# A fused Mamba and SDF kernel: two products with B made on ScalarE in transposed form and turned back on TensorE, and half of a GpSimd product made on VectorE

**Profiler page.** The page is one execution under the profiler, slowest core; times in us unless marked ns, Lnnn a source line. Parts: engine busy times, 40 slices in busy tenths (PEclk is TensorE's granted clock), DMA queues, the critical chain, the costliest instruction groups (busy, mean ns, idle before and its releaser), DMA issues. The chain is left out here.

```text
span 2173.1 us, 30108 instructions; the slowest of 8 cores (2159.3 to 2173.1 us)
## 1 busy us (share of the span) xinstructions
PE 1744.8 (80%) x10680; PEld 525.9 (24%) x10680; DVE 2023.1 (93%) x1717; ACT 1539.3 (71%) x2283; POOL 1613.5 (74%) x434
## 2 busy tenths in 40 slices
PE   3677877777788878888878887777875699999997
PEld 1222222222222222222222222222221121222221
DVE  4599999999999999999999999999999698889995
ACT  1666676777767776667677677776774379999997
POOL 3399999999999999999999999999999500000000
PEclk9789898988877888777887788888775799999999
DMA  6656555566666665656555556666655411100001
GB/s 206 167 136 154 143 142 139 137 143 153 150 149 143 147 156 143 150 139 150 147 142 141 137 137 147 152 153 151 143 146 120 110 41 32 12 12 12 12 12 16
DMA packets 146724, 261.98 MB, mean 121 GB/s; under 512 B 21776, under 2 KB 22256, under 8 KB 146576
## 3 DMA queue, kind: packets, MB, share of 16 engines
q1 hardware_dynamic: 142208, 253.84, 47.8%
q0 software_dynamic: 3504, 5.89, 2.0%
q10 hardware_dynamic: 864, 0.34, 0.1%
HBM read 211.75 MB, written 48.23 MB: 120 GB/s over the span
## 5 line engine op out<-in xcount | busy, mean ns | idle before, releaser
L1074 POOL TENSOR_TENSOR arena<-arena 128x2048 f32<-128x2048 f32 x255 | 1060.4, 4173 | 45.8 <-DVE arena L1248 45.0
L928 ACT ACTIVATE ps<-arena,a_neg 128x512 f32<-128x512 f32 x512 | 347.2, 691 | 375.0 <-DVE arena L1248 374.0
L1257 DVE TENSOR_TENSOR_SCAN arena<-ps,carried,arena 128x512 f32<-128x512 f32 x512 | 612.6, 1257 | 0.0
L1248 DVE TENSOR_TENSOR_SCAN arena<-arena,carried,ps 128x512 f32<-128x512 f32 x508 | 607.3, 1256 | 0.0
L1088 POOL TENSOR_TENSOR arena<-arena 128x2048 f32<-128x2048 f32 x128 | 533.5, 4168 | 40.9 <-DMA arena<-du_d 40.9
L592 PE MATMUL ps<-arena,sel 128*32 128x512 f32 x2048 | 286.2, 665 | 89.6 <-ACT ps L901 44.1
L1103 POOL DMA_DIRECT2D out<-arena x16 | 13.9, 868 | 437.0 <-ACT arena L1026 437.0
L917 ACT ACTIVATE arena<-arena,a_neg 128x512 f32<-128x512 f32 x512 | 326.6, 709 | 4.9 <-DMA arena<-delta_d 4.5
L1228 DVE TENSOR_TENSOR ps<-ps,arena 128x1024 f32<-128x1024 f32 x254 | 297.0, 1214 | 11.7 <-PE ps L576 11.7
L1015 ACT ACTIVATE arena<-ps,b2t 128x1024 f32<-128x1024 f32 x256 | 272.1, 1119 | 32.3 <-PE ps L750 32.1
L1361 DVE SCALAR_TENSOR_TENSOR arena<-arena,neg_p 128x2048 f32<-128x2048 f32 x127 | 292.9, 2344 | 1.6 <-PE ps L750 1.6
(11 more groups left out here) (158 smaller groups left out, 1656.9 us busy)
## 6 DMA issues: line engine op xcount, KB each, us to landing
arena<-du_d SPq DMA_DIRECT2D x252, 256.0 KB, 5.1
arena<-delta_d SPq DMA_DIRECT2D x252, 256.0 KB, 6.2
arena<-c_d SPq DMA_DIRECT2D x256, 128.0 KB, 4.4
arena<-b_d SPq DMA_DIRECT2D x256, 64.0 KB, 2.6
delta_d<-arena SPq DMA_DIRECT2D x32, 512.0 KB, 4.7
du_d<-arena SPq DMA_DIRECT2D x32, 512.0 KB, 5.3
arena<-in_x SPq DMA_DIRECT2D x16, 512.0 KB, 19.3
xr<-in_x SPq DMA_DIRECT2D x32, 256.0 KB, 2.8
```

The costliest lines, as they stand in the source:

```text
L928: A(four[:, e, :], drep[:, 4 * half + e, :], ACT.Exp, scale=a_neg[:, 4 * half + e, g:g + 1]).then_inc(s_dAo, 1)
L1074: nc.gpsimd.tensor_tensor(hc[at % CR], H[at % HR], c, ALU.mult).then_inc(s_ch, 1)
L1248: V.tensor_tensor_scan(H[2 * at % HR][:, e, :], dA[at % DR][:, e, :], four[:, e, :], carried[:, m, e:e + 1], ALU.mult, ALU.add).then_inc(s ...
L1257: V.tensor_tensor_scan(H[(2 * at + 1) % HR][:, e, :], four[:, e, :], dBu[at % BR][:, e, :], carried[:, m, e:e + 1], ALU.mult, ALU.add).the ...
```

**Timings so far.**

| | us |
|---|---|
| time, median of 2 runs | 2170.49 (2167.84 to 2173.14) |
| the profiled execution's own time | 2175.14 |
| its span, slowest core (3) | 2173.1 |
| spans of the 8 cores | 2159.3 to 2173.1 |
| granted TensorE clock, mean by core | 0.855 to 0.892 |
| busy in the span: TensorE | 1744.8 (80%) |
| VectorE | 2023.1 (93%) |
| ScalarE | 1539.3 (71%) |
| GpSimd | 1613.5 (74%) |

**Computes.**

```python
def _mamba(xn, W_in, conv_w, conv_b, W_xproj, W_dt, b_dt, A_log, D, W_out):
    # xn: (B, L=16384, 128); d_inner 256, d_state 16
    xz = xn @ W_in.T
    xin, z = jnp.split(xz, 2, axis=-1)
    xc = causal_depthwise_conv4(xin) + conv_b
    u = silu(xc)
    dt, Bm, Cm = jnp.split(u @ W_xproj.T, [8, 24], axis=-1)
    delta = softplus(dt @ W_dt.T + b_dt)
    A = -jnp.exp(A_log)

    def step(h, xs):
        d_t, B_t, C_t, u_t = xs
        dA = jnp.exp(d_t[..., None] * A)
        h = dA * h + (d_t * u_t)[..., None] * B_t[:, None, :]
        y = jnp.einsum('bdn,bn->bd', h, C_t)
        return (h, y)
    ...
    y = ys + u * D
    return (y * silu(z)) @ W_out.T

x = x + L0(group_norm(x))      # layer norm, then _mamba over all 16384 positions
x = x + L1(group_norm(x))      # small per-pixel networks, then a sigmoid per depth
```

**Patch.** Units 4 to 6 of a tile take the states in the order 2, 1, 0 instead of 0, 1, 2, so that units 2 and 4 both use state group 2. For these two units (pairs 1 and 2) of tiles 1 to 31 the product is made in another way: TensorE transposes the 32 rows of B and all of delta u of the next tile into the PSUM bank `brep` (positions on partitions); ScalarE copies them to SBUF and makes the product as 16 activations of 128 x 256, in which B is the per-partition scale; TensorE turns each unit back with 16 transposes of 128 x 128 into `four`, in two parts of 8, where VectorE's scan reads it. Tile 0 keeps the old way. VectorE then makes two of four products of even units, and besides these the upper half (2 of 4 groups) of unit 5's product, with B spread once more by TensorE; GpSimd makes the lower half. The lists of TensorE, ScalarE and VectorE are reordered around this. Constants used only at the start or in the second layer share memory with the new buffers, and the scratch size of dynamic DMA is set to 1024.

```diff
+STATES_OF = (0, 1, 2, 3, 2, 1, 0, 3)
+TURNED = 2
+GROUPS_BY_PE = 3
+BY_COLUMNS = (1, 2)
+BLOCKS = L // P
...
-    return m // 4, m % 4
+    return m // 4, STATES_OF[m]
+
+
+def by_dve(n):
+
+    return [p for p in range(PAIRS) if n == 0 or p not in BY_COLUMNS]
+
+
+def spreads(n, p):
+
+    whole = 0 if n == 0 else PAIRS + (n - 1) * len(by_dve(1))
+    return whole + len([j for j in by_dve(n) if j < p])
...
+        turned = sb("turned", [P, BLOCKS, GROUPS, P])
+        du_t = sb("du_t", [P, BLOCKS, 2 * P])
+        b_t = [sb(f"b_t{i}", [P, BLOCKS * 4]) for i in range(2)]
...
             def replicate_b(n, p):
                 pe.wait_ge(s_rows, n + 1)
 
-                since(pe, s_p, 2 * (PAIRS * n + p))
+                since(pe, s_p, 2 * spreads(n, p))
                 if p == 0 and n == 0:
                     pe.wait_ge(s_sz, 1)
+                if p == 2:
+                    pe.wait_ge(s_dutc, 2 * (n + 1))
+                if p == 3:
+                    pe.wait_ge(s_pd, n + 1)
                 if p == 3 and real(n + 2):
                     pe.wait_ge(s_sz, 2 * (n + 2) + 1)
+                elif p == 3 and real(n + 1):
+                    pe.wait_ge(s_dutc, 2 * (n + 1))
                 _, g = unit(2 * p)
                 mm(brep, bsel[:, g, :], rows[n % 2], start=True, stop=True).then_inc(s_br, 1)
 
+            def turn_b(n):
+                pe.wait_ge(s_rows, n + 1)
+
+                pe.wait_ge(s_p, 2 * spreads(n - 1, 2 if n == 1 else 1))
+                for k in range(BLOCKS):
+                    m = nc.tensor.transpose(brep[:, 32 * k:32 * k + 32], rows[n % 2][B_ROW:B_ROW + 32, k * P:(k + 1) * P],
+                                            idn[B_ROW:B_ROW + 32, B_ROW:B_ROW + 32])
+                m.then_inc(s_bt, 1)
+
+            def turn_du(n, part):
+                pe.wait_ge(s_du, n + 1)
+
+                if part == 0:
+                    pe.wait_ge(s_btc, n)
+                else:
+                    pe.wait_ge(s_dutc, 2 * (n - 1) + 1)
+                for k in range(2):
+                    for h in range(2):
+                        at = (2 * part + k) * P
+                        m = nc.tensor.transpose(brep[:, 2 * P * k + h * P:2 * P * k + h * P + P], du[:, h, at:at + P], idn)
+                m.then_inc(s_dut, 1)
+
+            def turn_back(n, p, pair):
+                half, _ = unit(2 * p)
+                if (p, pair) == (BY_COLUMNS[0], 0):
+                    pe.wait_ge(s_q, n)
+
+                pe.wait_ge(s_scan, 4 * (UNITS * n + 2 * p - 1) + 2 * pair + 2)
+                for e in (2 * pair, 2 * pair + 1):
+                    for k in range(BLOCKS):
+                        m = nc.tensor.transpose(four[:, e, k * P:(k + 1) * P], turned[:, k, 4 * half + e, :], idn)
+                m.then_inc(s_t, 1)
+
+            def replicate_b_of_odd(n):
+                pe.wait_ge(s_rows, n + 1)
+
+                if real(n + 1):
+                    pe.wait_ge(s_dutc, 2 * (n + 1))
+                pe.wait_ge(s_p, 2 * spreads(n, 3))
+                _, g = unit(5)
+                mm(brep, bsel[:, g, :], rows[n % 2], start=True, stop=True).then_inc(s_bh, 1)
...
-                if real(i):
-                    replicate_b(i, 1)
+                    replicate_b(0, 1)
                 if real(i - 1):
                     add_states(i - 1, 6)
                     add_states(i - 1, 7)
+                if real(i + 1) and i > 0:
+                    turn_b(i + 1)
                 if real(i + 2):
                     center_it(i + 2)
-                if real(i + 2):
                     variance(i + 2)
-                if real(i):
-                    replicate_b(i, 2)
-                    open_sums(i, 0)
+                if i == 0:
+                    turn_b(1)
+                if i > 0:
+                    turn_back(i, 1, 0)
+                    turn_back(i, 1, 1)
+                if real(i + 1):
+                    turn_du(i + 1, 0)
+                open_sums(i, 0)
                 if real(i - 1):
                     project_out(i - 1)
                 if real(i + 2):
                     conv(i + 2, 1)
-                if real(i):
-                    add_states(i, 0)
-                    add_states(i, 1)
-
+                if real(i + 1):
+                    turn_du(i + 1, 1)
+                if i == 0:
+                    replicate_b(0, 2)
+                if i > 0:
+                    turn_back(i, 2, 0)
+                add_states(i, 0)
+                if i > 0:
+                    turn_back(i, 2, 1)
+                add_states(i, 1)
+                replicate_b_of_odd(i)
                 if real(i + 2):
                     conv(i + 2, 0)
                     z(i + 2, 0)
-                if real(i):
-                    add_states(i, 2)
-                    add_states(i, 3)
+                add_states(i, 2)
                 if real(i + 2):
                     z(i + 2, 1)
-                if real(i):
-                    replicate_b(i, 3)
+                replicate_b(i, 3)
+                add_states(i, 3)
 
                 if real(i + 2):
                     c_dt_b(i + 2)
-                if real(i):
-                    open_sums(i, 1)
+                open_sums(i, 1)
                 if real(i + 2):
                     step_size(i + 2)
-                if i >= 0 and real(i + 1):
+                if real(i + 1):
                     replicate_b(i + 1, 0)
-                if real(i):
-                    add_states(i, 4)
-                    add_states(i, 5)
+                add_states(i, 4)
+                add_states(i, 5)
...
+            def keep_turned_b(n):
+                act.wait_ge(s_bt, n)
+                first = 4 * TURNED
+                A(b_t[n % 2][:, :].rearrange("p (k j) -> p k j", k=BLOCKS),
+                  brep[:, 0:32 * BLOCKS].rearrange("p (k r) -> p k r", k=BLOCKS)[:, :, first:first + 4], ACT.Copy).then_inc(s_btc, 1)
+
+            def keep_turned_du(n, part):
+                act.wait_ge(s_dut, 2 * (n - 1) + part + 1)
+
+                since(act, s_q, n - 1)
+                A(du_t[:, 2 * part:2 * part + 2, :], brep.rearrange("p (k d) -> p k d", k=2), ACT.Copy).then_inc(s_dutc, 1)
+
+            def times_b_by_columns(n, first, count):
+
+                if n > 0:
+                    if first == 0:
+                        act.wait_ge(s_btc, n)
+                        act.wait_ge(s_dutc, 2 * n)
+                        act.wait_ge(s_dve1, 5)
+                        since(act, s_t, 4 * (n - 1))
+                    for c in range(first, first + count):
+                        k, j = c // 4, c % 4
+                        a = A(turned[:, k, :, 32 * j:32 * j + 32], du_t[:, k, :].rearrange("p (e d) -> p e d", d=32), ACT.Copy, scale=b_t[n % 2][:, c:c + 1])
+                    if first + count == 4 * BLOCKS:
+                        a.then_inc(s_q, 1)
+
             def decay_odd(n, p):
                 half, g = unit(2 * p + 1)
                 for e in range(4):
 
                     act.wait_ge(s_scan, 4 * (UNITS * n + 2 * p) + e + 1)
                     A(four[:, e, :], drep[:, 4 * half + e, :], ACT.Exp, scale=a_neg[:, 4 * half + e, g:g + 1]).then_inc(s_dAo, 1)
+                    if p == 0:
+                        times_b_by_columns(n, 12 + e, 1)
+                    elif p >= 2 and real(n + 1):
+                        times_b_by_columns(n + 1, (0 if p == 2 else 6) + e, 1)
...
             def layer0(i):
+                times_b_by_columns(i, 10, 2)
+                if i > 0 and real(i + 1):
+                    keep_delta(i + 1)
+                decay_odd(i, 0)
+                if i == 0:
+                    decay(0, 1)
+                if real(i - 1):
+                    keep_last(i - 1, UNITS - 1)
+                keep_last(i, 0)
+                if real(i + 2):
+                    square(i + 2)
+                    carry_taps(i + 2)
+                if real(i + 1) and i > 0:
+                    keep_turned_b(i + 1)
+                if real(i + 2):
+                    rstd(i + 2)
+                decay(i, 2)
+
+                if real(i + 1) and i == 0:
+                    keep_turned_b(i + 1)
+                if real(i + 1):
+                    keep_turned_du(i + 1, 0)
+                decay_odd(i, 1)
+                skip(i, 0)
+                keep_last(i, 1)
+                keep_last(i, 2)
+                decay(i, 3)
+                if real(i - 1):
+                    keep_x1(i - 1)
+                if real(i + 1):
+                    keep_turned_du(i + 1, 1)
+
+                decay_odd(i, 2)
+                keep_last(i, 3)
+                keep_last(i, 4)
+                if real(i + 1):
+                    times_b_by_columns(i + 1, 4, 2)
+                if real(i + 2):
+                    silu_all(i + 2)
+                if real(i + 1):
+                    decay(i + 1, 0)
+
+                if real(i + 2):
+                    copy_rows(i + 2)
+                decay_odd(i, 3)
+                skip(i, 1)
```

(137 more changed lines are left out.)

35 lines of the change are left out of this document (15 added, 20 removed).

**Forecast.** GpSimd was taken to bound the new tile, winning at most 2.9 us x 31 tiles = 90 us. Less 0.8 us a tile for turned products on the path, 2.1 us x 31 = 65 us gave 2105 us, range 2072 to 2185.

**Effect.** Run time went down by 3.4%.

The kernel after took 2098.18 us, median of 12 runs, against 2173.17 us for the kernel before on the same chip. The ratio is 0.9655, 95% interval 0.9626 to 0.9684: 75 us less, or 2.4 us for each of the 31 tiles that work in the new way. In some executions of any of these kernels four of the eight cores, or all of them, run a few per cent longer at a lower clock; the ratios leave such executions out, and rows are read from cores that are not slowed.

A forecast was written before the change was run, and what follows sets the result against it.

The forecast's parts named there:

- GpSimd bounds the new tile, at most 90 us to win: GpSimd's products per tile: 50.1 us falls to 48.0, above VectorE's 46.7; at most 2.9 us x 31 tiles.
- ScalarE has room for the sixteen products and the copies: ScalarE per tile: products 0.35 us each, 7 us with copies, on 35 of 51, mostly inside scan waits (11 us).
- The transposes cost 9 to 11 us of TensorE a tile: TensorE per tile: 44 more transposes, one less spread of B, 0.2 to 0.25 us each, on top of some 40.
- The clock rises with less idling: TensorE's clock, 0.82 before, should rise because its waits on VectorE's product (2.76 us at 917 us) go.
- 0.8 us a tile for the turned products on the path: Allowance before pair 2's scan, which waits for TensorE's project out, a convolution half (4.4 us) and the turns.
- TensorE as the new bound, 2235 or 2180 us: Rival: TensorE at clock 0.82 needs 53 us a tile, 2235 us, milder about 2180; slower by over 2%: 0.20.
- the milder form of that other side: Weaker version of the rival in which TensorE becomes the bound: about 2180 us instead of 2235; no separate chance given.

**Why the prediction was right.**

**Main cause.** VectorE set the tile before (busy 50.2 of 50.9 us) with GpSimd close behind (49.5 us). The change takes 3.3 us off VectorE and 2.0 us off GpSimd, to 46.9 and 47.5 us, and the tile goes to 48.3 us, which is GpSimd's work and 0.8 us of waits. Both parts of the change are needed: the two products made in transposed form, and the half of one of GpSimd's products with B that VectorE now makes. With that half given back to GpSimd and the transposed products kept, the kernel took 2158 us (ratio 0.9929), with GpSimd busy 98.5% and VectorE only 91%. With the half moved and no transposed products it took 2201 us (ratio 1.013), with VectorE busy 99%. Together they gave 2098 us (ratio 0.9655).

The new order of the lists and the higher clock of TensorE came with the change, and neither was run alone. Neither can be the main cause. On the slowest core of the kernel before VectorE was idle only 18 of 1400 us, so with its work unchanged the most that could be won is some 0.7 us a tile, an estimate of 20 us in all against the measured 75. Five executions of the kernel before in which all eight cores had a clock of 0.887 or more took 2168 to 2174 us, within 6 us of its median of 2173.

**GpSimd bounds the new tile, at most 90 us to win: held.** Predicted 48.0 us of work; 47.5 us busy a tile measured. What the prediction didn't say is that VectorE stays just as close. Where the clock is 0.95, cutting one more group of 512 columns from GpSimd's product changed nothing: 941 and 940 scans in 1400 us, VectorE busy 98.3% and 98.2%.

**ScalarE has room for the sixteen products and the copies: held.** Estimated at 7 us a tile, measured 7.3 (35.7 to 43.0). One product was put at 0.35 us. It is recorded at 494 ns, and two in a row took 0.89 us, so some 0.40 us each. Twelve of the sixteen stand between decays that wait for scans, and the waits before those decays fell from 304 to 74 us. The Trainium skill, "ScalarE: Activation LUTs", section "What ACT_TABLE_LOAD costs", gives 186 ns + 0.833 ns per column for an activation with immediate operands, 93 ns more for each pointer operand, and an overlap of 93 ns back to back: for 256 columns and one pointer operand an estimate of 492 ns, and 399 ns in a row. The trace agrees, with 494 ns and about 400 ns.

**The transposes cost 9 to 11 us of TensorE a tile: too high.** Their rows add to 177 us in 29 tiles (turns back 128.6, delta u 35.4, B 13.1), 6.1 us. At the high clock 8 in a row took 1.04 us, 0.13 us each, and at the low one 16 took 3.41 us, 0.21 us each. The prediction had put one at 0.2 to 0.25 us, no less than its weight load of 0.20 us. For a transpose the load is recorded at 0.15 us, by itself more than the 0.13 us from one transpose to the next at the high clock, so the loads overlap with other work and set no such floor. The Trainium skill, "TensorE: Matmul & The Clock Gate", "Part 4: PE-mode transpose", has about 275 ns for one 128 x 128 bf16 transpose within a kernel. The recorded mean here, fp32, is 291 ns for one. That is how long one takes, not how often one can follow another: in a row at the high clock they come more than twice as fast.

**The clock rises with less idling: the rise held, the reason did not.** It went from 0.83 to 0.88 on the cores before to 0.93 to 0.95 after. But with no transposes and the reordered lists four cores were at 0.91 to 0.92 as well, with TensorE busy 74% of the stretch against 77% to 80% before, so they idled more. What sets the clock stays open. It is also worth little while VectorE bounds: in that kernel, cores at 0.92 and 0.82 did the same work in the same time, and in the profiled execution before, the cores at 0.83 took 2172 and 2173 us and those at 0.88 took 2159 to 2167. After the change GpSimd waited 22.3 us of the stretch on the core at 0.94 and 6.3 us on one at 0.95. On the first, nearly all of it falls in tiles in which the clock dips below 0.94 or in the one behind. The cores' spans follow, 2096.1 and 2075.8 us.

**0.8 us a tile for the turned products on the path: the size came out by luck, the place was wrong.** It was an allowance that nothing was worked out for. The limit of 90 us less the measured 75 us is 0.5 us a tile, and GpSimd's waits on the slowest core are 0.8 us (22.3 / 29). The prediction feared the place before the scan of pair 2, behind project out and half a convolution. There VectorE hardly waits for the turns: 1.1 us in all 29 tiles, both pairs together. The largest part of the loss, 13.6 of 22.3 us, stands at the pair ahead of it, pair 1 (a tile has four pairs of units, 0 to 3), behind the centering and the variance that TensorE does first. In a tile at the high clock, where the centering takes 1.12 us, GpSimd doesn't wait; in one at the low clock, where the centering and the variance take 2.08 us each, it waited 2.03 us.

**TensorE as the new bound, 2235 or 2180 us: did not come about, with a thin margin.** With each turn back done twice, 32 more transposes a tile, TensorE had 4.5 us more work and the kernel took 2204 us (ratio 1.014), all the gain lost and slower than before the change. Of the 3.4 us a tile VectorE waits 2.2 us for the turns themselves. So had the transposes cost the 9 to 11 us that were estimated, instead of 6.1, and had this run's share of it, three quarters, come through, the kernel would have taken some 2170 to 2210 us, an estimate, and near the milder form of that other side. That the forecast of 2105 us came so near to 2098 is luck in part: its sum holds no term for the transposes' own time on the path, and its allowance was for another place.

**Reordering is not free here.** With pair 1 turned back ahead of the variance, and normalizing behind its scan, the kernel took 2252 us (ratio 1.0364). The early scan ended at 910.9 us, and the next began at 917.3 us, since ScalarE's decays for it stood behind the logarithm of that variance. Where exactly the last 0.5 us a tile could be won stays open.

**What to carry to other kernels.**

When two engines are both above 97% busy in a stage, relief for one is worth only what the other lets through: add up each one's work per tile, and move work off both in one change. Work given to an engine with idle time, in small pieces between instructions that wait anyway, need not lengthen the tile, but what it feeds must be ready when the bound engine asks. Measure the room on that path by doubling the new work: here TensorE was busy 83% of the time, and yet most of 4.5 us more work came out as time.

**What was not expected of the hardware.**

Transposes of 128 x 128 fp32 in a row take 0.13 us each at the high clock, though one is recorded at 0.28 to 0.29 us. Doing the 32 turns back of a tile twice left the granted clock of the stage at 0.93, against 0.94.
